# Query corners interpolated by constant matmuls on TensorE instead of a multiply on GpSimd

## The edit

The corners are laid out anew by the host: qx holds, on the 128 partitions, the four corner pixels of the 32 points of a grid row, and along the free dimension the 32 rows and 64 channels; no weights are in it. A constant table grid_w takes the place of corner_w (512 KB in place of 1 MB). For each of the 16 pairs of grid rows one matmul takes the pair's 128 columns of qx as the stationary operand and 64 columns of grid_w as the moving one, into bank pB. ACT copies the two useful diagonal blocks (64 partitions each) to qf, whose other blocks were set to zero once at the start. The queries then take 4 matmuls for a half instead of 8, the second half into pB.

The work is placed two images ahead: in step 7 of body b, PE runs the first 8 matmuls for image b+2 before the projection and the last 8 behind the gate matmuls, and ACT copies each half out around the three `expert_relus`. POOL's multiply is gone, and the corners are loaded once the interpolation of the image before has read qx. Bodies 14 and 15 have no interpolation; images 0 and 1 are interpolated in the start.

```diff
-        corner_w = sb("corner_w", [P, 2, QUERIES])
+        grid_w = sb("grid_w", [P, GRID // 2, 2 * GRID])
-        qc = sb("qc", [P, 2, QUERIES])
+        qx = sb("qx", [P, GRID, CH])
+        qf = sb("qf", [P, GRID // 2, 2, GRID])
...
                 if due(2 * b):
-                    sp.wait_ge(qo_ready, 2 * b)
-                sp.dma_start(qc[:], ...).then_inc(qc_in, 16)
+                    sp.wait_ge(interp_full, 2 * b)
+                sp.dma_start(qx[:], ...).then_inc(qx_in, 16)
...
-                if nxt:
-                    load_corners(b + 1)
+                if not (isinstance(b, int) and b + 2 >= BATCH):
+                    load_corners(b + 2)
                 load_text(b, par)
...
+            nc.gpsimd.memset(qf[:], 0.0).then_inc(cleared, 1)
...
-            def weight_corners(b):
-                pool.wait_ge(qc_in, 16 * (b + 1))
-                nc.gpsimd.tensor_tensor(qc[:], qc[:], corner_w[:], ALU.mult).then_inc(qc_weighted, 1)
...
+            def interpolate(b, half):
+                if half == 0:
+                    pe.wait_ge(qx_in, 16 * (b + 1))
+                    if due(2 * b):
+                        pe.wait_ge(qo_ready, 2 * b)
+                    if due((b - 3) * CHUNKS + 2):
+                        pe.wait_ge(mix_read, (b - 3) * CHUNKS + 2)
+                else:
+                    pe.wait_ge(qf_ready, 2 * b + 1)
+                for j in range(GRID // 4):
+                    p = half * GRID // 4 + j
+                    mm = nc.tensor.matmul(pB[:, j * 2 * GRID:(j + 1) * 2 * GRID],
+                                          qx[:, 2 * p:2 * p + 2, :].rearrange("p y c -> p (y c)"), grid_w[:, p, :],
+                                          start=True, stop=True)
+                mm.then_inc(interp_full, 1)
...
             def queries(b, half):
+                pe.wait_ge(qf_ready, 2 * b + 2)
-                else:
-                    pe.wait_ge(qo_ready, 2 * b + 1)
...
-                    for x in range(2):
-                        mm = nc.tensor.matmul(pA[:, j * NW:(j + 1) * NW], qc[:, x, t * P:(t + 1) * P], wqo[:],
-                                              start=(x == 0), stop=(x == 1))
+                    lhs = qf[:, 2 * t:2 * t + 2].rearrange("p a y x -> p (a y x)")
+                    mm = nc.tensor.matmul((pA, pB)[half][:, j * NW:(j + 1) * NW], lhs, wqo[:], start=True, stop=True)
...
+            def interpolated(b, half):
+                act.wait_ge(interp_full, 2 * b + half + 1)
+                at = half * GRID // 4
+                src = pB[:].rearrange("p (r y x) -> p r y x", y=2, x=GRID)
+                nc.scalar.activation(qf[0:CH, at:at + GRID // 4, 0, :], src[0:CH, :, 0, :], ACT.Copy)
+                nc.scalar.activation(qf[CH:P, at:at + GRID // 4, 1, :], src[CH:P, :, 1, :], ACT.Copy).then_inc(qf_ready, 1)
...
-                if t == 7 and E:
-                    expert_relus(f, 1, 1)
+                if t == 7:
+                    if ahead(b):
+                        interpolated(b + 2, 0)
+                    if E:
+                        expert_relus(f, 1, 1)
+                    if ahead(b):
+                        interpolated(b + 2, 1)
```

More of the change, by code:

```diff
@@ L116, in active, with ahead @@
     return not isinstance(b, int) or 0 <= b - LAG[stage] < BATCH
+def ahead(b):
+    return not isinstance(b, int) or b + 2 < BATCH
 OFFSET_STEPS = 33
@@ L527, in mix @@
                         pe.wait_ge(gT_ready, s * CHUNKS)
+                    elif c == 1 and nxt:
+                        pe.wait_ge(qo_ready, 2 * b + 4)
                     if c == 2:
@@ L720, in start @@
                 turn_samples(1, 1)
+                interpolate(1, 0)
+                interpolate(1, 1)
                 pe.wait_ge(consts_in, 16 * len(CONSTS))
@@ L897, in after @@
                     move_gates(f, 2)
-                if t == 7 and E:
-                    expert_relus(f, 1, 1)
+                if t == 7:
+                    if ahead(b):
+                        interpolated(b + 2, 0)
+                    if E:
+                        expert_relus(f, 1, 1)
+                    if ahead(b):
+                        interpolated(b + 2, 1)
             def start():
+                interpolated(0, 0)
+                interpolated(0, 1)
                 queries_out(0, 0)
@@ L1467, in _constants @@
     w = axis[:, None, :, None] * axis[None, :, None, :]
-    wtab = np.repeat(w.reshape(2, 2, QUERIES), CH, axis=0).astype(np.float32)
+    wtab = np.zeros((2, 2, GRID, GRID // 2, 2, GRID), np.float32)
+    for x in range(GRID):
+        wtab[:, :, x, :, :, x] = w[:, :, :, x].transpose(1, 0, 2).reshape(2, 2, GRID // 2, 2)
+    wtab = wtab.reshape(P, GRID // 2, 2 * GRID)
     gy, gx = np.meshgrid(_REF_COORD, _REF_COORD, indexing="ij")
@@ L1494, in _layout @@
     lo = _REF_LOW
-    qcorn = np.empty((BATCH, 2, CH, 2, GRID, GRID), np.float32)
-    for yc in range(2):
-        for xc in range(2):
-            qcorn[:, yc, :, xc] = x[:, :, lo + yc][:, :, :, lo + xc]
+    qcorn = np.empty((BATCH, 2, 2, GRID, GRID, CH), np.float32)
+    for xc in range(2):
+        for yc in range(2):
+            qcorn[:, xc, yc] = x[:, :, lo + yc][:, :, :, lo + xc].transpose(0, 3, 2, 1)
     def padded(shape, *parts):
```

61 lines of the change are left out of this document (34 added, 27 removed).

## The computation

```python
q_feat = bilinear_sample(feature_map, ref[:, :, None, :])[:, :, 0]     # 32x32 fixed points of the image
queries = q_feat @ W_q.T
h = gelu(layer_norm(q_feat @ W_o1 + b_o1, ln_g, ln_b))
off = (h @ W_o2 + b_o2).reshape(B, Nq, NHEAD, 2) * OFFSET_SCALE
sampling_points = ref[:, :, None, :] + off * scale
sampled = bilinear_sample(feature_map, sampling_points)                # 8 points for each query
keys, values = sampled @ W_k.T, sampled @ W_v.T
out = softmax(q . k / sqrt(dh)) @ v                                    # per query and head
h = concatenate([out, txt], axis=1)                                    # 1024 + 77 tokens
h = h + lds(layernorm(h))                                              # linear recurrence and 10 taps
h = h + experts(layernorm(h))                                          # router, best 2 of 6 experts
```

## Where the time went without the edit

| | |
|---|---|
| Time, median of 3 runs | 1691.66 us (1689.19 to 1694.51) |
| The profiled execution | 1689.02 us |
| Its span, first to last instruction | 1687.2 us |
| PE / DVE busy | 1365.2 us (81%) / 1393.3 us (83%) |
| POOL / ACT busy | 1142.7 us (68%) / 717.0 us (42%) |
| POOL's multiply L408 | 16 instructions, 72.5 us, mean 4534 ns |
| POOL's gathers L425 | 1024 instructions, 1062.9 us, mean 1038 ns |

### Profiler output for the unedited kernel

One profiled execution on the slowest core, in us unless ns is written; L12 is line 12 of the kernel. 1 busy time (PEld: TensorE's weight loads), 2 busy tenths in 40 slices (PEclk: granted clock), 3 DMA queues, 4 the chain that ended last, 5 costly groups with the idle time before them and its releaser, 6 DMA issues.

```text
span 1687.2 us, 29228 instructions
## 1 busy us (share of the span) xinstructions
PE 1365.2 (81%) x8672; PEld 1098.0 (65%) x8672; DVE 1393.3 (83%) x4178; ACT 717.0 (42%) x1937; POOL 1142.7 (68%) x1052
## 2 busy tenths in 40 slices
PE   2344576888979798897889888897989889999897
PEld 1344475766858586775768676675768676767564
DVE  4387898989999987999799897999799999998422
ACT  0213325353544545353453635453354536463532
POOL 4777787777777777677767777677767777673000
PEclk9966789998999999999999999999999999999999
DMA  3333434333333333233333423333333423231000
GB/s 116 100 121 88 125 88 124 89 103 107 103 112 104 114 90 107 94 102 112 111 93 100 127 83 108 96 103 112 109 99 95 129 86 108 87 106 44 6 5 10
DMA packets 75346, 160.81 MB, mean 95 GB/s; under 512 B 38689, under 2 KB 40225, under 8 KB 72993
## 3 DMA queue, kind: packets, MB, share of 16 engines
q0 software_dynamic: 49152, 134.28, 27.4%
q1 hardware_dynamic: 26016, 24.39, 4.7%
HBM read 154.09 MB, written 4.51 MB: 94 GB/s over the span
## 4 chain that ended last, share of the span: by engine, by line
PE 34%; DVE 20%; issue 20%; POOL 20%; ACT 4%; DMA 2%; DVEq 1%; SPq 0%; POOLq 0%; ACTq 0%
POOL G L425 19%; PE kv L483 7%; PE ring L608 5%; DVE G L1100 4%; PE pA L451 3%; PE ring L596 2%; PE ring L587 2%; PE ring L583 2%; PE pA L538 2%; PE pB L538 2%; DVE g L1115 2%; PE ring L610 2%; DMA G<-in_fm_rows,idx 1%; DVE hats L1075 1%; PE tbank L472 1%
## 5 line engine op out<-in xcount | busy, mean ns | idle before, releaser
L425 POOL DMA_INDIRECT G<-in_fm_rows,idx x1024 | 1062.9, 1038 | 369.9 <-issue 307.0
L483 PE MATMUL kv<-wkv,sT 128*128 128x128 f32 x2048 | 302.3, 309 | 188.3 <-DVE prodv L1142 180.8
L483 PEld LDWEIGHTS kv<-wkv,sT 128*128 128x128 f32 x2048 | 281.5, 220 | 219.5 <-DVE prodv L1142 115.0
L1100 DVE TENSOR_TENSOR G<-G,w 128x512 f32<-128x512 f32 x432 | 291.6, 680 | 37.4 <-DMA G<-in_fm_rows,idx 37.4
L831 ACT ACTIVATE a<-ring,b 128x384 f32<-128x384 f32 x288 | 165.6, 579 | 192.9 <-PE ring L587 118.2
L777 ACT ACTIVATE G<-G,w 128x64 f32<-128x64 f32 x640 | 161.0, 335 | 179.5 <-DMA G<-in_fm_rows,idx 179.0
L768 ACT ACTIVATE sT<-tbank 128x512 f32<-128x512 f32 x256 | 137.1, 586 | 134.2 <-PE tbank L472 134.0
L1115 DVE TENSOR_TENSOR g<-G 128x512 f32<-128x512 f32 x256 | 173.5, 680 | 0.4 <-ACT G L777 0.4
L583 PE MATMUL ring<-X,w 128*128 128x384 f32 x288 | 126.2, 547 | 44.3 <-DVE states L1220 19.3
L472 PE MATMUL tbank<-ident,g 128*128 128x128 f32 x1024 | 139.5, 281 | 18.1 <-DVE g L1115 18.0
L472 PEld LDWEIGHTS tbank<-ident,g 128*128 128x128 f32 x1024 | 123.4, 148 | 32.8 <-DVE g L1115 19.6
(11 more groups left out here) (134 smaller groups left out, 2184.8 us busy)
## 6 DMA issues: line engine op xcount, KB each, us to landing
qc<-in_qcorn SPq DMA_DIRECT2D x16, 1024.0 KB, 5.7
G<-in_fm_rows,idx POOLq DMA_INDIRECT x1024
out<-fin SPq DMA_DIRECT2D x32, 96.0 KB
corner_w<-in_wtab SPq DMA_DIRECT2D x1, 1024.0 KB, 6.9
out<-fin SPq DMA_DIRECT2D x16, 64.0 KB
w<-in_w_in SPq DMA_DIRECT2D x2, 192.0 KB, 2.5
H<-in_txt SPq DMA_DIRECT2D x16, 19.2 KB
out<-fin SPq DMA_DIRECT2D x16, 19.2 KB
```

Of the source, the lines that this page charges most:

```text
L425: nc.gpsimd.indirect_dma_start(out=G[:, t, k * 4 * CH:(k + 1) * 4 * CH], out_offset=None, in_=fm_rows, in_offset=bass.IndirectOffsetOnAxis ...
L483: mm = nc.tensor.matmul(kv[:, k, :], sT[t % 2][:, k, :], wkv[:], start=True, stop=True)
L1100: V.tensor_tensor(view, view, w4[par][:, t, 4 * k:4 * (k + PIECE)].unsqueeze(2).to_broadcast([P, 4 * PIECE, CH]), ALU.mult).then_inc(g_wei ...
```

## Measured

Run time went down by 2.6%.

| | before | after |
|---|---|---|
| Time, median of 4 runs each | 1692.72 us (1689.19 to 1694.51) | 1649.48 us (1647.65 to 1652.04) |
| Ratio after / before, 95% interval | | 0.9738 (0.9715 to 0.9761) |
| Span of the profiled execution | 1687.2 us | 1647.4 us |
| Ordinary body / body with the loop's jump | 92.77 / 98.05 us | 91.64 / 95.86 us |

The forecast of 1650 us came out to within 1 us, and that closeness is luck: over images 4 to 14, the gain from the multiply came out 5.0 us smaller than its terms and the price of the rest 3.6 us smaller too, so that the two errors nearly cancel.

The account below looks back on a forecast made before the run. DVE was taken to bound full bodies, PE behind it, POOL only bodies 0 to 2. From 1689.0 us, -42.8 - 6.6 - 11.5 + 26.4 - 4.0 - 1.0 = -39.5 gave 1650 us; 8 times in 10, 1627 to 1680 us.

Parts of the forecast that it names:

- DVE's stalls: Bodies 3 to 13: one DVE instruction stands beside POOL's multiply in each; removing it was taken in full, -42.8 us.
- The clock behind the stall: PE's projection behind the stall returns to 2.4 GHz, giving DVE 1.1 us in each of six bodies: -6.6 us.
- The first bodies: Bodies 0 to 2, paced by POOL: a multiply becomes a 0.30 us gap, -13.2 us less 1.7 for body 2: -11.5 us.
- The narrow matmuls: PE, 64 columns: 0.11 us a record (other bound 0.054); a body gets +3.54 us in step 7, -1.76 in step 0.
- Where this lies: Steps 7 and 0: copies delay ACT's weighting and exponential; prodv 4.0 us late, 2.9 or 1.8 left after fin's wait.
- The term of +26.4 us: Net price of step 7 over eleven bodies: six times 2.9 and five times 1.8 us.
- The start: DVE's stall at 30.24 goes (-4.2 us); added narrow matmuls against halved queries come out about even: -4.0 us.
- Body 14: Body 14 has the shorter queries without an interpolation: -1.0 us.
- Step 7 nearly free: Rival, chance 0.15: narrow matmuls cost by their columns, so step 7 costs +6 in place of +26.4 us: 1629 us.
- the slower case: Rival, chance 0.05: PE idles in step 0, its clock falls, a body pays 7.3 us: +14 us, 1703 us.
- the hidden stall: Rival, chance 0.05: DVE's stall was hidden anyway, 42.8 and 6.6 us drop out: 1699 us (half hidden, 1674).
- Nothing absorbs it: Rival, chance 0.17: each body pays 4.0 us on ACT's queue or by the corner load, 44 us in all: 1667 us.

Follow-up runs that it names:

- the one with steps 3 and 4: The changed kernel with both interpolation groups moved from step 7, one each to steps 3 and 4, the corner load starting behind step 4: 1587.97 us.
- the two runs with one group left in step 7: The changed kernel, first group moved to step 3; the other stays behind the gate matmuls (second place, 1633.94 us) or ahead of the projection (first place, 1614.43 us).

## Afterwards

### Where the prediction was right and where wrong, point by point

The time by stretches of the profiled executions, from the first gather of one image to that of another:

| Stretch | before | after | change | by the prediction's terms |
|---|---|---|---|---|
| start to image 0 | 41.71 | 36.43 | -5.3 | -4.0 |
| images 0 to 4 | 364.04 | 346.63 | -17.4 | -15.6 |
| images 4 to 14 | 952.92 | 934.64 | -18.3 | -19.6 |
| images 14 to 15 | 90.40 | 92.78 | +2.4 | -0.3 |
| image 15 to the end | 238.13 | 236.92 | -1.2 | 0 |

The last column shares out the sum: -11.5 and the stall of body 3 (-4.1) for images 0 to 4; ten stalls (-38.7), five times the clock (-5.5) and ten payments of step 7 (+24.6) for images 4 to 14; the last payment (+1.8), the last gain of the clock (-1.1) and body 14 (-1.0) behind them.

*DVE's stalls.* The mechanism was right: taken out and put back, the multiply costs what DVE loses beside it. The size was too high. For images 4 to 14 the terms were 38.7 us of stalls and 5.5 us of clock, 44.2 together; the kernel before without its multiply gained 39.2 us there. The stalls themselves came off in full: DVE's busy time in these ten bodies fell by 40.0 us. What failed is that nothing would come back: DVE's waits at pix, by a slower clock at a place that the prediction didn't look at, sum to 7.0 us there where they were 1.8, and that is about what the clock behind the stalls was to give. Two readings behind "I take all" were loose. The two waits before fin are 2.8 of the 6.3 us of idle time, and 2.2 us are a wait for the gates. And not whichever instruction meets the multiply stands: a reduction (av, at 872.34) takes its usual 1.01 us beside it.

*The clock behind the stall.* Right for its place: 1.00 in place of 0.54, and DVE's next fin stands 22.0 us behind the first gather, where it stood at 23.8 (body with the jump), 1.8 us earlier against 1.1 in the sum. The slow stretch in step 0 of that body stays (0.62 before, 0.76 after).

*The first bodies.* Right that POOL sets the pace, its gap falling from a multiply to 0.30 us. The 1.7 us taken back for body 2 were not due: the period of that image shrank by 5.2 us. That of image 0 shrank by only 2.7 where 4.4 were taken; the three together gained 12.4 us against 11.5.

*The narrow matmuls.* The nearer row was right: 0.108 us a record where 0.11 was taken and 0.054 was the other bound. The Trainium skill, "TensorE: Matmul & The Clock Gate", section "LDWEIGHTS (loading the stationary operand)", lets the load cost by the stationary columns alone, by an estimate from its formula 0.107 us for 128: the trace agrees, now with a row for 64 moving columns.

*Where this lies.* The path was right (copies, weighting of tile 2, exponential, prodv, part of it absorbed at fin), and in an ordinary body its length nearly so. Two rows of DVE, of the kernel before and the changed one, mark the same instruction in step 7:

```profile
722.29 0.35 DVE L1227 TENSOR_TENSOR h<-pA,H 128x192 f32<-128x192 f32 x1
```

```profile
692.95 0.35 DVE L1272 TENSOR_TENSOR h<-pA,H 128x192 f32<-128x192 f32 x1
```

From there DVE's prodv comes 4.3 us later than before (4.0 were forecast), and fin 3.6 us later (2.9 forecast), as its wait shrank by 0.8 us only. The waits at prodk (1.19) and the gates (0.69), which the prediction had left out, are parts of the 4.3 us.

The term of +26.4 us was mis-sized all the same. Like for like, the changed kernel takes 21.0 us more over images 4 to 14 than the kernel before without its multiply, where the term has +24.6. It is the difference of two parts. Gross, step 7 costs 4.5 us in an ordinary body and 5.4 us in one with the jump, as the run without interpolation shows; the prediction had 4.0, or 2.9 and 1.8 net of fin's wait. On the other side it gave the shorter queries nothing in these bodies. The run without interpolation differs from the kernel before without its multiply by these queries with their second bank and by what the clock makes of them; the corner load is issued at nearly the same place of an ordinary body in both (72.1 and 70.9 us behind the first gather). Its bodies are 2.0 and 4.8 us shorter. Over images 4 to 14: -39.2 for the multiply, -28.4 for the queries with all that goes with them, +49.3 for the interpolation in step 7, together -18.3 us; the prediction had -44.2, 0 and +24.6. How much of the -28.4 the queries make without the second bank or the clock was not tried.

*The start.* It gained 5.3 us where 4.0 were forecast. About even, the prediction said of all but the stall. Without the multiply the first gather comes 9.0 us earlier, and the interpolation takes 3.8 us of that back; its group runs at the slow pace of that place, as expected:

```profile
15.05 3.68 PE L452 MATMUL pB<-grid_w,qx 128*128 128x64 f32 x16 [2.22 <-ACT qf L783]
```

*Body 14.* Missed: the stretch from image 14 to 15 grew by 2.4 us. It still pays step 7 of body 13 in full (prodk 1.19, gates 0.60, prodv 2.68 us), and no multiply stood there before that could pay for it. The prediction also took fin's wait there for 2.27 us, as in the bodies with the jump; it was 1.27 us (at 1407.10), so that by its own working 2.7 us and not 1.8 were due.

*Corner load.* It is issued earlier in the run without interpolation and in the one with steps 3 and 4 than in the changed kernel, and the ordinary bodies of both stand at POOL's pace. No wait for the gathers was seen that its place explains. The run without interpolation can't tell its part from the rest, as it has the early load too; but the two runs with one group left in step 7 still load behind that group, and gain 15 and 35 us all the same. A later load was not tried by itself.

*The rivals.* Step 7 nearly free, the slower case and the hidden stall are out. "Nothing absorbs it", 4.0 us a body, was nearest to the gross price; against it stood the 28.4 us that came with the shorter queries.

### What to carry to other kernels

Compare the place of added work before its amount: the same sixteen records cost from 1.5 to 4.5 us of an ordinary body in step 7, and nothing that shows in it in either of two waits of PE that the trace of the changed kernel had. The number to watch is the idle time of the engine that bounds the loop (here DVE, 82 us busy in every version with no multiply or fill on POOL): a gain that appears as less busy time there can come back as idle time, and each wait that is removed lets the next one show. When a sum comes out right, take its terms apart by runs that undo one of them; here -44 and +25 were -39 and +21, and the +21 was -28 and +49.

### What the runs showed that was not expected

A fill on GpSimd, which reads nothing, stops DVE's TENSOR_SCALAR until it ends (1.92 us in place of 0.22), while two-input operations pass beside it (0.66 us). And the granted clock decides up to 2 us of a body far from the change: 0.80 late in step 3 of the kernel without its multiply (0.9 us at pix), 0.82 in step 0 with one group at step 7's second place (1.7 us between bodies that differ in little else), 1.00 throughout both bodies shown with the groups in steps 3 and 4.
